# Layer 0's experts on tokens sorted by expert

### What does this kernel compute?

```python
scores = jnp.einsum('bnd,ed->bne', x, expert_tokens)
_, topk_idx = jax.lax.top_k(scores, 2)
outputs = jnp.zeros_like(x)
for i in range(8):
    w = jnp.mean((topk_idx == i).astype(x.dtype), axis=-1, keepdims=True)
    h = gelu(x @ W1[i] + b1[i])          # 128 -> 512
    h = gelu(h @ W2[i] + b2[i])          # 512 -> 512
    y = h @ W3[i] + b3[i]                # 512 -> 128
    outputs = outputs + y * w
# beside it, on the same x: the scan
xs = jnp.cumsum(dB_u * dA_cumsum, axis=1) / (dA_cumsum + 1e-12)
s = (jnp.einsum('bldn,bln->bld', xs, C) + u * D) @ W_out + b_out
x = x + s * silu(outputs)
```

### Which lines change?

Each token is computed by its two experts only. `sort_tokens` takes the place of the router: it finds for each of the 4096 pairs of token and choice a place in a table in DRAM in which each expert's rows begin at a multiple of 256, and which expert owns each of 23 blocks of 256 rows. During `scan_inputs` GpSimd scatters the rows (128 values and a tag with the number of the pair) by 32 indirect transfers, 128 rows each. The loop goes over the 23 blocks: for each, SP reads the owner and fetches that expert's weights in three pieces (1.64 MB in all), and the block's rows; PE transposes the rows; the matmuls have 256 columns, the third ones 128; DVE adds the bias, and GpSimd scatters the results by their tags with two indirect transfers. The 32 scan steps are laid over the blocks at 4 steps in 3 blocks. `combine` reads the two results of each token back, sums them in PSUM and applies silu. The last scan inputs, which were prepared in the loop, are prepared in `scan_inputs`. The core of the diff:

```diff
 HID = 512
 HB = HID // P
-E0_COLS = HID + HB * HID + HB * P
+PIECES0 = (HID + HB, HB * HID + HB, HB * P + P)
+E0_COLS = sum(PIECES0)
+TOP0 = 2
 N_EXP0 = 8
-
-
...
-
+ROWS0 = 256
+BLOCKS0 = (TOP0 * TOK + 8 * (ROWS0 - 1)) // ROWS0
+TAGGED = P + 1
+X_RING = 5
...
-def scan_inputs(kit, xn, low, delta, suffix, rows):
+def scan_inputs(kit, arrivals, sorted_rows, places, slots_dram, xn, low, delta, suffix, rows, stacked, rest, du, y):
...
+        @block.gpsimd
+        def _(pool):
+            pool.wait_ge(arrivals.filled, 16)
+            for j in range(NT):
+                for k in range(TOP0):
+                    nc.gpsimd.indirect_dma_start(slots_dram, bass.IndirectOffsetOnAxis(ap=places[:, k, j:j + 1], axis=0),
+                                                 sorted_rows[:, k, j, :], None).then_inc(arrivals.scattered, 16)
...
+def sort_tokens(kit, name, src, gate, top, block_rows, n_blocks, work, tokens, places, block_experts):
...
+                nc.tensor.transpose(kit.bank(4 + j // 4)[:, (j % 4) * P:(j % 4 + 1) * P], kit.slot(src)[:, j * P:(j + 1) * P],
+                                    kit.c("ident")).then_inc(turned, 1)
...
+            nc.tensor.matmul(kit.bank(1)[:, 0:N_E * NT], kit.c("earlier"), any_e.rearrange("p n j -> p (n j)"), start=True, stop=False)
...
+            for k in range(top):
+                then(nc.vector.tensor_tensor(picked, place, chosen[k], ALU.mult))
+                then(nc.vector.tensor_reduce(place_f, picked.rearrange("p n j -> p j n"), AX.X, ALU.add))
+                then(nc.vector.tensor_copy(places[:, k, :], place_f[:, :, 0]))
...
+            then(nc.vector.tensor_reduce(owner, ended, AX.X, ALU.add))
...
-def experts_and_scan(kit, dram, landed, xn, weights, acc, h1, h2, delta, rows, stacked, rest, du, suffix, y, halves):
...
+def experts_and_scan(kit, arrivals, dram, slots_dram, results_dram, block_experts, xn, h1, h2, delta, stacked, du, suffix, y,
+                     decays_at, work_at, scan_at, small_at):
...
+    def scan_steps(i, half):
+        return [k for k in range(n_steps) if 3 * k // 2 == 2 * i + half]
...
-            for e in range(2, N_EXP0):
-                sp.wait_ge(expert_out, NC * (e - 1))
-                sp.dma_start(kit.experts[:, (e % 2) * E0_COLS:(e % 2 + 1) * E0_COLS], dram[e]).then_inc(landed[e % 2], 16)
+            def fetch(n, b):
+                e = sp.value_load(block_experts[:, b:b + 1], min_val=0, max_val=N_EXP0 - 1)
+                piece = dram[bass.ds(e, 1), :, starts[n]:starts[n] + PIECES0[n]].rearrange("a p n -> p (a n)")
+                sp.dma_start(ring[n][b % 2], piece).then_inc(landed[n][b % 2], 16)
+
+            def fetch_rows(b):
+                if b >= X_RING:
+                    sp.wait_ge(arrivals.returned[(b - X_RING) % 2], 32 * ((b - X_RING) // 2 + 1))
+                sp.dma_start(rows_in[b % X_RING], slots_dram[b * ROWS0:(b + 1) * ROWS0].rearrange("(h p) n -> p h n", p=P)
+                             ).then_inc(rows_landed[b % X_RING], 16)
+
+            for b in range(2):
+                fetch(0, b)
+            sp.wait_ge(arrivals.scattered, 16 * TOP0 * NT)
+            for b in range(2):
+                fetch_rows(b)
+            for b in range(2):
+                fetch(1, b)
+            for b in range(2):
+                fetch(2, b)
+            for i in range(n_blocks):
+                if i + 2 < n_blocks:
+                    sp.wait_ge(gelu_done, max(8 * i, 4))
+                    fetch(0, i + 2)
+                    fetch_rows(i + 2)
+                if 1 <= i and i + 1 < n_blocks:
+                    sp.wait_ge(gelu_done, 8 * i + 4)
+                    fetch(1, i + 1)
+                if 2 <= i:
+                    sp.wait_ge(taken, i - 1)
+                    fetch(2, i)
+            for r in range(2):
+                sp.wait_ge(arrivals.returned[r], 32 * ((n_blocks - 1 - r) // 2 + 1))
...
+            def turn_rows(b):
+                pe.wait_ge(rows_landed[b % X_RING], 16 * (b // X_RING + 1))
+                if b >= 4:
+                    pe.wait_ge(taken, b - 3)
+                for h in range(2):
+                    last = nc.tensor.transpose(kit.bank(3)[:, h * P:(h + 1) * P], rows_in[b % X_RING][:, h, 0:P], kit.c("ident"))
+                last.then_inc(x_turned, 1)
...
+            def third(b):
+                w = ring[2][b % 2]
+                pe.wait_ge(landed[2][b % 2], 16 * (b // 2 + 1))
+                pe.wait_ge(gelu_done, min(8 * (b + 1) + 4, 8 * n_blocks))
+                pe.wait_ge(x_ready, min(b + 4, n_blocks))
+                if b >= 1:
+                    pe.wait_ge(taken, b)
+                for h in range(2):
+                    for k in range(HB):
+                        last = nc.tensor.matmul(kit.bank(3)[:, h * P:(h + 1) * P], second_hidden[b % 2][:, k, h * P:(h + 1) * P],
+                                                w[:, k * P:(k + 1) * P], start=k == 0, stop=k == HB - 1)
+                last.then_inc(expert_out, 1)
...
+            turn_rows(0)
+            for i in range(n_blocks + 2):
+                for k in scan_steps(i, 0):
+                    spread_step(k)
+                if i < n_blocks:
+                    first(i)
                 for m in range(HB):
+                    if 1 <= i <= n_blocks:
+                        second(i - 1, m)
+                    if m == 1 and i + 1 < n_blocks:
+                        turn_rows(i + 1)
+                for k in scan_steps(i, 1):
+                    spread_step(k)
                 if i >= 2:
                     third(i - 2)
...
+            def decays(steps):
+
+                for k in steps:
+                    if k >= 3:
+                        act.wait_ge(decayed, k - 2)
+                        act.wait_ge(weighted, k - 2)
+                    if k == steps[0]:
+                        nc.scalar.preload_act_table_set("natural_log_exp_and_others")
+                    nc.scalar.activation(decay[k % 3], kit.slot(suffix)[:, k % 2 * SEQ:(k % 2 + 1) * SEQ], ACT.Exp,
+                                         scale=a_neg[:, k // 2:k // 2 + 1]).then_inc(decay_ready, 1)
+                for k in steps:
+                    act.wait_ge(decay_ready, k + 1)
+                    nc.scalar.activation(inv[k % 3], decay[k % 3], ACT.Ln, bias=kit.c("eps_scan")).then_inc(log_ready, 1)
+                for k in steps:
+                    act.wait_ge(log_ready, k + 1)
+                    nc.scalar.activation(inv[k % 3], inv[k % 3], ACT.Exp, scale=-1.0).then_inc(inv_ready, 1)
...
+            for i in range(n_blocks + 2):
+                steps = scan_steps(i, 0) + scan_steps(i, 1)
+                if i == 0:
+                    decays(steps)
+                if i < n_blocks:
+                    w = ring[0][i % 2]
                     for m in range(HB):
+                        gelu(first_hidden[i % 2][:, m], w[:, HID + m:HID + m + 1])
                 for m in range(HB):
+                    if 1 <= i <= n_blocks:
+                        w = ring[1][(i - 1) % 2]
+                        gelu(second_hidden[(i - 1) % 2][:, m], w[:, HB * HID + m:HB * HID + m + 1])
+                    if m == 1 and i > 0 and steps:
+                        decays(steps)
...
+            def take_rows(b):
+                dve.wait_ge(x_turned, b + 1)
+                nc.vector.tensor_copy(x_block[b % 2], kit.bank(3)[:, 0:ROWS0]).then_inc(x_ready, 1)
+
+            def take_result(b):
+                dve.wait_ge(expert_out, b + 1)
+                if b >= 2:
+                    dve.wait_ge(arrivals.returned[b % 2], 32 * (b // 2))
+                bias = ring[2][b % 2][:, HB * P:HB * P + P].unsqueeze(1).broadcast_to([P, 2, P])
+                nc.vector.tensor_tensor(rows_out[b % 2].rearrange("p (h n) -> p h n", n=P),
+                                        kit.bank(3)[:, 0:ROWS0].rearrange("p (h n) -> p h n", n=P), bias, ALU.add).then_inc(taken, 1)
+
+            take_rows(0)
+            for i in range(n_blocks + 2):
+                for k in scan_steps(i, 0):
+                    scan_step(k)
+                if i + 1 < n_blocks:
+                    take_rows(i + 1)
+                for k in scan_steps(i, 1):
+                    scan_step(k)
                 if i >= 2:
+                    take_result(i - 2)
...
+            def give_back(b):
+                pool.wait_ge(taken, b + 1)
+                for h in range(2):
+                    to = rows_in[b % X_RING][:, h, P:P + 1].bitcast(U32)
+                    nc.gpsimd.indirect_dma_start(results_dram, bass.IndirectOffsetOnAxis(ap=to, axis=0),
+                                                 rows_out[b % 2][:, h * P:(h + 1) * P], None).then_inc(arrivals.returned[b % 2], 16)
+
+            for i in range(n_blocks + 2):
+                for k in scan_steps(i, 0) + scan_steps(i, 1):
+                    add_step(k)
+                if i >= 2:
+                    give_back(i - 2)
...
+def combine(kit, name, results_dram, top, scale, func, rows_at, dst):
...
```

(206 more changed lines are left out.)

204 lines of the change are left out of this document (127 added, 77 removed), and 1 row of the table SMALL.

### What did one profiled run look like?

The page is one execution under the profiler, slowest core; times in us unless marked ns, Lnnn a source line. Parts: engine busy times, 40 slices in busy tenths (PEclk is TensorE's granted clock), DMA queues, the critical chain, the costliest instruction groups (busy, mean ns, idle before and its releaser), DMA issues. The chain is left out here.

```text
span 2905.5 us, 30420 instructions
## 1 busy us (share of the span) xinstructions
PE 2558.6 (88%) x11560; PEld 1070.6 (37%) x11560; DVE 1709.0 (59%) x2356; ACT 1230.4 (42%) x1427; POOL 282.6 (10%) x350
## 2 busy tenths in 40 slices
PE   6899999999859999977997898766669999967997
PEld 3344444444322333323444634235512333223443
DVE  3324444344459888844554644598668888834333
ACT  2555555455423666662222222200214666652333
POOL 0012212112210000000000000041020000000000
PEclk6899999999977999996998978865668999986999
DMA  3000000000012222101000000000012222110000
GB/s 117 0 22 0 22 22 22 22 22 0 0 15 28 30 30 32 24 12 44 0 0 25 1 1 0 0 0 1 1 22 26 29 33 30 21 51 0 15 0 15
DMA packets 24673, 53.50 MB, mean 18 GB/s; under 512 B 11376, under 2 KB 11376, under 8 KB 22768
## 3 DMA queue, kind: packets, MB, share of 16 engines
q1 hardware_dynamic: 24384, 51.21, 9.4%
q10 hardware_dynamic: 144, 0.35, 0.0%
HBM read 27.03 MB, written 1.05 MB: 10 GB/s over the span
## 5 line engine op out<-in xcount | busy, mean ns | idle before, releaser
L977 DVE TENSOR_REDUCE scratch<-psum 128x1 f32<-128x512 f32 x1024 | 683.3, 691 | 93.9 <-PE psum L916 83.6
L1040 ACT ACTIVATE slots<-psum 128x1024 f32<-128x1024 f32 x512 | 523.8, 1024 | 339.4 <-PE psum L928 334.5
L603 PE MATMUL psum<-slots,experts 128*128 128x512 f32 x1280 | 560.1, 597 | 11.4 <-PEq L115 6.9
L916 PE MATMUL psum<-slots 96*128 96x512 bf16 x1024 | 426.5, 418 | 45.6 <-DMA slots<-experts 30.6
L603 PEld LDWEIGHTS psum<-slots,experts 128*128 128x128 f32 x1280 | 244.9, 192 | 311.3 <-issue 301.4
L895 PE MATMUL psum<-slots 128*32 128x256 f32 x4096 | 325.9, 391 | 1.8 <-ACT slots L1040 1.7
L664 ACT ACTIVATE slots<-psum,small_sb 128x512 f32<-128x512 f32 x256 | 172.2, 686 | 323.6 <-PE psum L603 323.2
L928 PE MATMUL psum<-slots 99*128 99x512 bf16 x1024 | 309.0, 383 | 0.0
L916 PEld LDWEIGHTS psum<-slots 96*128 96x128 bf16 x1024 | 99.1, 97 | 353.8 <-DVE scratch L977 237.5
L717 DVE TENSOR_TENSOR slots<-slots 128x1024 f32<-128x1024 f32 x32 | 39.2, 1225 | 306.9 <-ACT slots L682 306.9
L895 PEld LDWEIGHTS psum<-slots 128*32 128x32 f32 x4096 | 81.2, 108 | 218.8 <-issue 201.1
(11 more groups left out here) (247 smaller groups left out, 2775.9 us busy)
## 6 DMA issues: line engine op xcount, KB each, us to landing
slots<-experts SPq DMA_DIRECT2D x384, 48.0 KB
experts<-experts_in SPq DMA_DIRECT2D x8, 1536.0 KB, 6.6
slots<-scratch SPq DMA_DIRECT2D x256, 1.5 KB
slots<-slots SPq DMA_DIRECT2D x128, 32.0 KB
experts<-experts_in SPq DMA_DIRECT2D x8, 512.0 KB, 5.0
experts<-experts_in SPq DMA_DIRECT2D x1, 3072.0 KB, 9.7
small_sb<-small_in SPq DMA_DIRECT2D x1, 1927.0 KB, 10.5
slots<-sel_in SPq DMA_DIRECT2D x1, 1920.0 KB, 18.8
```

The lines of the kernel that those rows point to most:

```text
L603: last = nc.tensor.matmul(kit.bank(g % 4), lhs, rhs, start=n == 0, stop=n == len(operands) - 1)
L916: nc.tensor.matmul(kit.bank(c), qs[0:PAIR_ROWS, r, t * P:(t + 1) * P], ks[0:PAIR_ROWS, r, c * CH:(c + 1) * CH], start=True, stop=True).the ...
L977: nc.vector.tensor_reduce(half_max[:, i % 2, t, c:c + 1], kit.bank(c), AX.X, ALU.max, negate=True).then_inc(maxed, 1)
L1040: nc.scalar.activation(probs[:, u % RING, :], banks_b[u % 2], ACT.Exp, scale=scale).then_inc(exped, 1)
```

### How fast was the old version?

| what | value |
|---|---|
| time, median of 3 runs | 2905.15 us (2904.44 to 2905.6) |
| span of the profiled execution | 2905.5 us |
| PE busy | 2558.6 us (88%) |
| DVE busy | 1709.0 us (59%) |
| ACT busy | 1230.4 us (42%) |
| POOL busy | 282.6 us (10%) |
| DMA | 53.50 MB, mean 18 GB/s |

### Faster or slower?

Change in run time: -8.3%.

The kernel after takes 2663.8 us (median of 4 runs, 2662.83 to 2664.78) against 2905.38 us for the kernel before, measured beside it (4 runs, 2904.44 to 2907.16): a ratio of 0.9169, 95% interval 0.9156 to 0.9182. The profiled execution has a span of 2662.8 us.

The account below looks back on a forecast made before the run. The prediction took TensorE to bound the loop before, and PE, ACT and DVE waiting in turn after; layer 0 ends near 110 + 380 + 40 = 530 us instead of 811, gaining 280: 2625 us, range 2570 to 2715.

Parts of the forecast that it names:

- The loop before is bound by TensorE, and the change cuts its columns by 2.8: Layer 0's loop: PE busy throughout at full clock before; matmul columns fall from 32 x 512 to 23 x 256.
- 12.5 us of PE work a block, the spreads included: Loop, per block: 40 half passes, 16 shorter ones, four transposed passes and 1.4 spreads take PE about 12.5 us.
- 16 us a block, since PE, DVE and ACT hang on each other in turn: Loop: waits between engines make a block 16 us; 23 blocks and two draining rounds take about 380 us, before about 710.
- PE, ACT and DVE have nearly equal work: Loop after the change: the three engines' work is nearly equal, PE about 12.5 us and ACT about 11 us a block.
- The loop starts near 110 us: Ahead of layer 0's loop: 32 scatters are added, spreading of weights goes; start near 110 us instead of 88.
- the bounds of 22 to 75: Ahead of the loop: 32 scatters take 22 to 75 us, bounded by 0.68 us an issue and 2.34 us a POOL operation.
- 40 us from the loop's end to layer 0's end: Behind the loop: the 40 us term in layer 0's sum of 530 us.
- 15 us more than the old merge: Behind the loop: combining the results costs about 15 us more than the old merge.
- Slower, if an indirect transfer holds POOL for 8 us: Scatters ahead of and in the loop: 8 us or more each puts the start at about 315 us; slower given 0.05.
- The time of 2955 us: Whole kernel in the slower case: loop start at about 315 us and 22.5 us a block give about 2955 us.
- Nothing behind layer 0 changes: Rest of the program after layer 0: no change; the whole gain of 280 us lies in layer 0.

Follow-up runs that it names:

- the earlier copy: DVE's copy of the next block's transposed rows put ahead of the scan step, against the kernel after: 2646.0 us; with decays also one block earlier, 2639.2 us.

### Why was the prediction right, and where it was off?

The main cause of the measured gain of 242 us is that the experts now cost PE 10.7 us for each of 23 blocks of 256 rows, where before they and the scan filled a loop of 708.6 us that PE set. The 10.7 us are shown twice: nine more blocks without a scan step added 96 us, 10.7 us each, with PE busy throughout; and with the scan left out of the loop the 23 real blocks took 259.7 us. The loop after takes 434.4 us, because the scan laid over the blocks costs 174.7 us there: PE stands idle for 98.5 us more than without it, and is busy for 76.2 us more, 44.1 of them in the scan's own matmuls, the rest in expert passes at a lower granted clock.

- *The loop before is bound by TensorE, and the change cuts its columns by 2.8.* Right: PE was busy for 695.4 of the loop's 708.6 us.
- *12.5 us of PE work a block, the spreads included* (the matmuls that copy each scan step's rows of B and C over the partitions). Right for passes at full clock, too low as they ran. With the scan left out of the loop PE was busy for 250.9 us, 10.9 a block; with the scan's decays (exponentials on ACT) computed only once, ahead of the loop, for 291.3 us, 12.7 a block at a granted clock of 0.94; in the kernel after for 327.1 us, 14.2 a block at 0.86. That weight loads might not hide behind shorter passes had no place in the sum, and they did not make PE wait: it was busy in all of 75.6 us in the blocks without a scan step.
- *16 us a block, since PE, DVE and ACT hang on each other in turn.* The mechanism was right, the size was not: 18.2 us measured, and the loop took 434 us instead of the 380 forecast. The sum left 92 us of the loop for waiting and draining (380 less 23 x 12.5), and PE stood idle for 107.3; this is 15 of the missing 54 us. The other 40 are PE's busy time, 327 us against 288. The term that was put at nothing is what a wait does to the passes behind it: after 4.8 us of idleness 16 passes took 3.75 us at a granted 0.50, where with no wait ahead they took 1.95 at 1.00. Over the whole loop the third layer's passes took 70.7 us, and 44.9 with the scan left out. About 100 us of the 174.7 go with the decays: with decays computed only once the loop took 334.9 us. Moving them one block earlier, with nothing else changed, gave 51 us back (2612.4 us).
- *PE, ACT and DVE have nearly equal work.* Roughly: 327, 241 and 230 us busy in the loop. DVE's scan steps, which have no price in the sum, became dearer beside POOL: the scan instruction took 2.80 us in the mean instead of 2.29, the product of two SBUF operands 1.46 instead of 1.23, together 24 us over 32 steps. What part of it reached the loop's time is not shown.
- *The loop starts near 110 us.* Right: 110.4. A scatter held POOL for 1.18 us in the mean and 32 of them for 47 us in all, inside the bounds of 22 to 75.
- *40 us from the loop's end to layer 0's end.* Too much: 25.3 us. The forecast's own words, 15 us more than the old merge, give 28.6, since 13.6 us lay behind the loop before. The surplus made up for part of the loop's 54 by luck.
- *Slower, if an indirect transfer holds POOL for 8 us.* It held it for 1.1 to 1.2 us, and this way was closed by a factor of seven. The time of 2955 us given for it does not follow from its terms: 315 + 23 x 22.5 + 40 us for layer 0 make 2967.
- *Nothing behind layer 0 changes.* Right: 2092.7 us against 2094.9.

The sum was 110 + 380 + 40 = 530 us for layer 0, and measured were 110.4 + 434.4 + 25.3 = 570.1. The time of 2663.8 us lies 39 us above the forecast of 2625, inside the range of 2570 to 2715; with 28.6 us behind the loop the forecast would have been 11 us lower.

### What carries over to other kernels?

When a loop that one engine sets is made shorter, price what was hidden under it anew: here experts of 260 us, and a scan that had been hidden but for its spreads in a loop of 709 us, made 434 us together. Look at where in the block each engine's queue puts the operation that another engine needs next, and add to a wait of some microseconds on PE what the passes behind it lose at half clock: 1.8 us behind a wait of 4.8 us here. An order is judged only in its surroundings: the earlier copy gained 18 us with late decays and lost 27 us with early ones.

### What did the runs show of the hardware?

The slower DVE operations were not expected. L905 to L912 are a scan step on DVE, L949 and L951 the two operations of one on POOL. In the timeline of the kernel after, where two scan steps follow each other:

```profile
335.80 2.36 POOL L949 TENSOR_TENSOR slots<-slots 128x1024 f32<-128x1024 f32 x1 [11.89 <-DVE slots L916]
...
335.96 1.21 DVE L905 TENSOR_TENSOR slots<-slots,psum 128x1024 f32<-128x1024 f32 x1
...
337.21 2.04 DVE L908 TENSOR_TENSOR slots<-slots 128x1024 f32<-128x1024 f32 x1
...
338.24 3.22 POOL L951 TENSOR_TENSOR slots<-slots 128x1024 f32<-128x1024 f32 x1
...
339.28 4.33 DVE L912 TENSOR_TENSOR_SCAN slots<-consts_sb,slots 128x1024 f32<-128x1024 f32 x1
```

Alone the last three take 1.23, 2.35 and 2.29 us. DVE and POOL take turns: DVE's product starts at 337.21 while POOL's first operation runs until 338.16, and ends 1.09 us after that, at 339.25; POOL's second starts at 338.24, and ends 2.21 us after the product, at 341.46; the scan starts at 339.28 and ends at 343.61, 2.15 us after POOL's end. The product with one operand in PSUM (L905) keeps its 1.21 us beside POOL. The Trainium skill, page "SBUF — State Buffer", section "Who interferes with whom", states that a DVE instruction with two SBUF inputs contends with a GpSimd instruction that reads SBUF, that the contention is an exclusive lock on a shared port pair, and that issue order decides who blocks. The trace agrees, with the times above.

An indirect transfer can be held up by DVE too: ahead of the loop, one that was issued at 74.21 us during a scan instruction on DVE (74.00 to 76.24) took 2.85 us, where most take 0.96, and ended 0.82 us behind the scan. In the loop the scatters of results took 1.09 us in the mean, and 0.96 with the scan left out.
